# A transformer layer on eight cores: V kept in plain rows and read back strided, later token tiles requested by ScalarE, no half-width V steps, and K and Q weights read twice from their f32 source

## The diff under test

The four half-width V steps are gone: all sixteen V steps have 512 columns, the weights load as whole blocks, and V's weights are arranged for that on the host. V's results are stored as plain rows of 512 columns, and each of the 16 attention tiles reads its v with eight strided transfers in pieces of 256 bytes. Token tiles 8 to 15 are requested on ScalarE's queue instead of SyncE's. The copy w_sc is dropped: units 16 to 31 of K and Q read the f32 weights again. In down, the first weights of quarters 1 and 3 are requested one by one in chunks 4 to 11 in place of two ahead of the loop and six in chunks 1 to 3, and the last store of h moves behind the request of h for chunk 5, with a semaphore of its own.

```diff
-NV = 18
-NS = 50
-
-
-def v_step(s):
-
-    if s < 4:
-        return s % 2, 0, s // 2 * 256, 256
-    return (s - 2, 0, 0, 512) if s < 10 else (s - 10, 1, 0, 512)
+NV = 16
+NS = 48
+
+
+def product_step(s):
+
+    return (s % 8, 0) if s < NV else ((s - NV) % 8, (s - NV) // 16)
...
-X_SLOT = (0, 1, 2, 3, 4, 5, 6, 2, 0, 1, 4, 5, 7, 8, 7, 8)
+X_SLOT = (0, 1, 2, 3, 4, 5, 6, 8, 7, 0, 4, 5, 8, 7, 8, 7)
...
-    w_sc = nc.dram_tensor("w_sc", [16, 128, 4096], BF16)
...
             def store_v(s, q):
-                pair, w, c0, n = v_step(s)
+                w, pair = s // 8, s % 8
                 i, fh = q // 2, q % 2
                 quad = fh * 2 + w
-                h0, h1 = c0 // 128, (c0 + n) // 128
                 e.wait_ge((s_q11, s_q12, s_q21, s_q22)[q], s + 1)
                 e.dma_start(
-                    out=vg_sc.ap()[2 * pair + i][quad * 32:(quad + 1) * 32, :].rearrange(
-                        "(h k) (r d) -> (k r) h d", h=4, r=16)[:, h0:h1, :],
-                    in_=vst[q][:, c0:c0 + n].rearrange(
-                        "p (h d) -> p h d", d=128)).then_inc(s_vst[q], 16)
-
-            e.wait_ge(s_vh[1], 32)
+                    out=vg_sc.ap()[2 * pair + i][:, quad * 512:(quad + 1) * 512],
+                    in_=vst[q][:]).then_inc(s_vst[q], 16)
+
+            e.wait_ge(s_vw[2], 64)
             load_x(2)
-            e.wait_ge(s_vh[3], 32)
+            e.wait_ge(s_vw[1], 64)
             load_x(3)
-            e.wait_ge(s_vw[1], 32)
-            load_x(4)
-            e.wait_ge(s_vw[3], 32)
-            load_x(5)
-            load_x(6)
+            e.wait_ge(s_vw[3], 64)
+            for t in range(4, 8):
+                load_x(t)
             for s in range(NV):
-                store_v(s, 0)
-                if s == 6:
-                    e.wait_ge(s_app, 13)
-                    load_x(14)
-                store_v(s, 3)
-                store_v(s, 1)
-                if s == 6:
-                    e.wait_ge(s_app, 14)
-                    load_x(15)
-                store_v(s, 2)
-                if s == 1:
-                    for t in range(7, 10):
-                        load_x(t)
-                if s == 3:
-                    e.wait_ge(s_vs, 8)
-                    e.wait_ge(s_app, 6)
-                    for t in range(10, 14):
-                        load_x(t)
+                for q in (0, 3, 1, 2):
+                    store_v(s, q)
...
-                e.dma_start(out=vt[i % 2][:], in_=vg_sc.ap()[i]).then_inc(s_av[i % 2], 16)
-
-            def store_unit(n):
-                slot = unit_slot(n)
-                e.wait_ge(s_kw[slot], 32 * unit_loads(n))
-                e.dma_start(out=w_sc.ap()[n], in_=kraw[slot][:]).then_inc(s_wst[slot], 16)
-
-            store_unit(0)
+                for k in range(8):
+                    e.dma_start(
+                        out=vt[i % 2][k:128:8, :].rearrange("p (r d) -> p r d", r=16),
+                        in_=vg_sc.ap()[i][16 * k:16 * (k + 1), :].rearrange(
+                            "r (h d) -> h r d", h=16)).then_inc(s_av[i % 2], 16)
+
             for g in range(8):
...
-                for n in range(4 * g + 1, 4 * g + 5):
-                    if n < 16:
-                        store_unit(n)
...
+                    s_hend if (b, ku) == (1, 31) else s_hst[b], 16)
...
-                    e.wait_ge(s_hst[1], 16 * (4 * c + 3 if c else 32))
+                    e.wait_ge(s_hst[1], 16 * (4 * c + 3 if c else 31))
+                    if c == 0:
+                        e.wait_ge(s_hend, 16)
...
-                            load_bytes(1, 0, 0)
-                            load_bytes(3, 0, 0)
-                            e.wait_ge(s_hst[1], 16 * 31)
-                        store_h(b, pair, (v - 5) // 2 - b)
+                        else:
+                            store_h(b, pair, (v - 5) // 2 - b)
             for j in range(112):
                 if 4 <= j + 3 < 112:
                     wait_chunk_done(j - 1)
                     load_h(j + 3)
-                if 1 <= j < 4:
-                    load_bytes(1, j, 0)
-                    load_bytes(3, j, 0)
+                if j == 2:
+                    store_h(1, 0, 31)
+                if 4 <= j < 12:
+                    load_bytes((1, 3)[j % 2], (j - 4) // 2, 0)
...
-            def load_v_raw(w, q, half=(0, 1)):
-                for i in range(2 * half[0], 2 * half[-1] + 2):
+            def load_v_raw(w, q):
+                for i in range(4):
                     e.dma_start(out=vraw[w][q][:, i * 1024:(i + 1) * 1024],
                                 in_=wv_t[w, q][:, i * 1024:(i + 1) * 1024]).then_inc(
-                        (s_vh if half == (0,) else s_vw)[q], 16)
+                        s_vw[q], 16)
...
-                src = (wk_t, wq_t)[n // 8][n % 8] if n < 16 else w_sc.ap()[n - 16]
+                src = (wk_t, wq_t)[n // 8 % 2][n % 8]
...
-            for half in ((0,), (1,)):
-                for q in (0, 2, 1, 3):
-                    load_v_raw(0, q, half)
+            for q in (0, 2, 1, 3):
+                load_v_raw(0, q)
             e.wait_ge(s_app, NT - 1)
+            load_v_raw(1, 0)
+            e.wait_ge(s_app, NT)
             load_v_raw(1, 1)
-            e.wait_ge(s_app, NT)
-            e.wait_ge(s_mm, done(8, 2))
-            load_v_raw(1, 0)
             e.wait_ge(s_tp, NT)
             load_v_raw(1, 2)
-            e.wait_ge(s_mm, done(9, 1))
+            e.wait_ge(s_mm, done(7, 1))
             load_v_raw(1, 3)
-            e.wait_ge(s_vs, 11)
+            e.wait_ge(s_vs, 7)
             load_unit(0)
-            e.wait_ge(s_mm, done(17, 5))
+            e.wait_ge(s_mm, done(15, 5))
             load_unit(1)
             load_unit(2)
             for n in range(3, 32):
                 e.wait_ge(s_mm, done(NV + n - 2, 3))
                 e.wait_ge(s_ks, 4 * (n - 1))
-                e.wait_ge(s_wst[unit_slot(n)], 16 * unit_loads(min(n - 2, 14 + n % 2)))
-                if n == 16:
-                    e.wait_ge(s_wst[0], 16)
                 load_unit(n)
...
-                v_sum(0, i, (0,))
+            ln_tile(2)
+            ln_negmr(2)
+            v_sum(0, 0)
+            ln_tile(3)
+            ln_negmr(3)
+            v_sum(0, 1)
+            v_sum(0, 2)
+            ln_tile(4)
             t_add(0)
+            v_sum(0, 3)
+            ln_negmr(4)
+            pair_sums(1)
             c22_add(0)
             c12_add(0)
-            for t in range(2, 4):
-                ln_tile(t)
-                ln_negmr(t)
-            pair_sums(1)
-            c11_add(1)
-            t_add(1)
-            v_sum(0, 0, (1,))
-            c22_add(1)
-            c12_add(1)
-            for i in range(1, 4):
-                v_sum(0, i, (1,))
-            c11_add(2)
-            t_add(2)
-            ln_tile(4)
-            c22_add(2)
-            c12_add(2)
-            ln_negmr(4)
-            c11_add(3)
-            t_add(3)
             ln_tile(5)
-            c22_add(3)
-            c12_add(3)
             ln_negmr(5)
-            pair_sums(2)
-            ln_tile(6)
-            c11_add(4)
-            ln_negmr(6)
-            ln_tile(7)
-            t_add(4)
-            ln_negmr(7)
-            ln_tile(8)
-            c22_add(4)
-            c12_add(4)
-            ln_negmr(8)
-            pair_sums(3)
-            ln_tile(9)
-            ln_negmr(9)
-            for s in range(5, NV):
-                ahead = s < 8
+            for s in range(1, NV):
+                ahead = s < 6
                 if ahead:
-                    ln_tile(2 * s)
+                    ln_tile(2 * s + 4)
                 c11_add(s)
                 if ahead:
-                    ln_negmr(2 * s)
-                    ln_tile(2 * s + 1)
-                if s == 10:
+                    ln_negmr(2 * s + 4)
+                    ln_tile(2 * s + 5)
+                if s == 8:
                     v_sum(1, 2)
                     v_sum(1, 3)
                 t_add(s)
                 if ahead:
-                    ln_negmr(2 * s + 1)
-                if s < 9:
-                    pair_sums(s - 1)
-                if s == 9:
+                    ln_negmr(2 * s + 5)
+                if s < 7:
+                    pair_sums(s + 1)
+                if s == 7:
                     v_sum(1, 0)
                     v_sum(1, 1)
                 c22_add(s)
                 c12_add(s)
-                if 14 <= s:
-                    unit_sum(0, s - 14)
+                if 12 <= s:
+                    unit_sum(0, s - 12)
...
-                        ins = e.matmul(out[:, 0:n],
-                                       xf[i // 4][p - 1][:, c * 512 + i % 4 * 128:
-                                                         c * 512 + (i % 4 + 1) * 128],
-                                       vform[w][p - 1].ap().rearrange(
-                                           "p (h c f) -> p c h f", h=2, c=8)[
-                                               :, c, half[0]:half[-1] + 1, :],
```

(148 more changed lines are left out.)

28 lines of the change are left out of this document (7 added, 21 removed).

## The computation

```python
def attn(x):                      # x = layernorm(x)
    q = (x @ wq.T).reshape(b, s, 16, 128)
    k = (x @ wk.T).reshape(b, s, 16, 128)
    v = (x @ wv.T).reshape(b, s, 16, 128)
    q, k = apply_rope(q), apply_rope(k)
    scores = einsum('bshd,bstd->bsht', q, k) / sqrt(128)
    attn = einsum('bsht,bstd->bshd', softmax(scores), v)
    return attn.reshape(b, s, 2048) @ wo.T
def ffn(h):                       # h = layernorm(x); 8-bit weights, one scale per row
    g = h @ Wg.T                  # 2048 -> 8192
    u = h @ Wu.T
    return (silu(g) * u) @ Wd.T   # 8192 -> 2048
x = x + attn(layernorm(x))
x = x + ffn(layernorm(x))
```

## Baseline

| | |
|---|---|
| time, 3 runs | 3382.34, 3517.36, 4008.28 us |
| profiled execution: its time | 3375.28 us |
| its span on the slowest core | 3373.5 us |
| spans of the 8 cores | 3347.8 to 3373.5 us |
| PE busy | 3253.5 us (96%) |
| DVE, ACT, POOL busy | 2006.1, 1095.9, 188.0 us |
| DMA packets | 207506, of which under 512 B 46992 |
| HBM read, written | 329.55 MB, 134.22 MB |
| chain that ended last | PE 91%, DMA 3%, DVE 2% |

### Its profile

The page is one execution under the profiler, slowest core; times in us unless marked ns, Lnnn a source line. Parts: engine busy times, 40 slices in busy tenths (PEclk is TensorE's granted clock), DMA queues, the critical chain, the costliest instruction groups (busy, mean ns, idle before and its releaser), DMA issues.

```text
span 3373.5 us, 50502 instructions; the slowest of 8 cores (3347.8 to 3373.5 us)
## 1 busy us (share of the span) xinstructions
PE 3253.5 (96%) x15778; PEld 1522.5 (45%) x15920; DVE 2006.1 (59%) x3141; ACT 1095.9 (32%) x1858; POOL 188.0 (6%) x204
## 2 busy tenths in 40 slices
PE   4899999999999999999999999999997999999998
PEld 3444444455554444444444444444443444444443
DVE  4633444467778777777777777777775125533255
ACT  3622434356654333333333333433341220010200
POOL 1000001100102000000000000000000011110131
PEclk8789999999999999999999999999999999999999
DMA  8444987656651332233233323332338665875555
GB/s 191 113 83 110 221 199 200 194 151 200 194 157 49 69 63 53 58 69 63 51 60 69 63 49 62 69 63 45 66 63 175 217 203 199 267 233 187 180 195 187
DMA packets 207506, 433.49 MB, mean 128 GB/s; under 512 B 46992, under 2 KB 120848, under 8 KB 198928
## 3 DMA queue, kind: packets, MB, share of 16 engines
q1 hardware_dynamic: 188816, 363.15, 40.9%
q0 software_dynamic: 16128, 50.34, 7.5%
q10 hardware_dynamic: 2304, 16.78, 1.2%
HBM read 329.55 MB, written 134.22 MB: 137 GB/s over the span
## 4 chain that ended last, share of the span: by engine, by line
PE 91%; DMA 3%; DVE 2%; issue 1%; ACT 1%; POOL 0%; SPq 0%; DVEq 0%; POOLq 0%; ACTq 0%
PE ps L1403 45%; PE ps L1431 22%; PE ps L1277 10%; PE ps L1349 6%; PE ps L1258 6%; DMA har<-a_sc 1%; DMA kraw<-wq_t 1%; DMA vraw<-wv_t 1%; DMA xrow<-x_own 0%; PE ps L1302 0%; PE ps L1362 0%; DVE bn L751 0%; PE ps L1212 0%; PE ps L1324 0%; DMA kraw<-wk_t 0%
## 5 line engine op out<-in xcount | busy, mean ns | idle before, releaser
L1403 PE MATMUL ps<-x2q,ws 128*128 128x512 f16 x4096 | 905.9, 379 | 5.2 <-DVE yg L1055 3.5
L1431 PE MATMUL ps<-wdb,har 128*128 128x512 bf16 x3512 | 773.7, 380 | 22.8 <-DMA har<-a_sc 10.7
L1403 PEld LDWEIGHTS ps<-x2q,ws 128*128 128x128 f16 x4096 | 400.6, 98 | 489.2 <-issue 6.6
L1431 PEld LDWEIGHTS ps<-wdb,har 128*128 128x128 bf16 x3584 | 351.1, 98 | 445.3 <-issue 25.4
L1403 PE MATMUL ps<-x2s,wq 128*128 128x512 f16 x2048 | 463.6, 379 | 0.0
L1670 ACT ACTIVATE m<-ps 128x512 f32<-128x512 f32 x256 | 152.6, 597 | 736.3 <-DVE hx L1110 519.0
L1403 PEld LDWEIGHTS ps<-x2s,wq 128*128 128x128 f16 x2048 | 200.4, 98 | 241.7
L1610 ACT ACTIVATE wq<-gu 128x1024 f16<-128x1024 uint8 x264 | 263.2, 1047 | 0.0
L960 DVE SCALAR_TENSOR_TENSOR wdb<-uq,uq 128x2048 bf16<-128x2048 uint8 x48 | 117.1, 2439 | 211.5 <-PE ps L1431 211.5
L1349 PE MATMUL ps<-wo,aT 128*128 128x512 bf16 x992 | 225.0, 379 | 9.2 <-ACT aT L1635 8.2
L1624 ACT ACTIVATE wdb<-uq 128x2048 bf16<-128x2048 uint8 x32 | 61.1, 1909 | 527.8 <-PE ps L1431 527.8
(11 more groups left out here) (116 smaller groups left out, 2988.6 us busy)
## 6 DMA issues: line engine op xcount, KB each, us to landing
har<-a_sc SPq DMA_DIRECT2D x224, 512.0 KB, 5.4
a_sc<-hx SPq DMA_DIRECT2D x63, 896.0 KB, 13.1
gu<-gu_t SPq DMA_DIRECT2D x66, 512.0 KB, 4.3
xrow<-x_own SPq DMA_DIRECT2D x16, 1024.0 KB, 10.1
w_sc<-kraw SPq DMA_DIRECT2D x16, 1024.0 KB, 10.7
kraw<-w_sc POOLq DMA_DIRECT2D x32, 512.0 KB, 5.5
xr<-x_own SPq DMA_DIRECT2D x16, 1024.0 KB, 7.7
y_sc<-xr ACTq DMA_DIRECT2D x16, 1024.0 KB, 3.9
```

What stands on the lines that cost most here:

```text
L1403: ins = e.matmul(gu_bank(kb, b, p), lhs[:, c * 128:(c + 1) * 128], x2[:, c * 512:(c + 1) * 512], start=(c == 0), stop=(c == 7))
L1431: ins = e.matmul(bank(tt), har[j % 4][:, (tt // 4) * 2048 + cc * 512 + (tt % 4) * 128: (tt // 4) * 2048 + cc * 512 + (tt % 4 + 1) * 128], ...
```

## Timing with the edit

Change in run time: -0.64%.

The kernel became a little faster: the ratio to the kernel before is 0.9936, with a 95% interval from 0.9915 to 0.9957. The profiled execution took 3348.68 us where that of before took 3375.28 us.

A forecast was written before the change was run, and what follows sets the result against it. PE was taken to bound the kernel nearly everywhere; -25 (V) + 5 (K and Q) + 5 (attention) - 10 (down) = -25 us took 3382 us to 3357 us, with a range of 3310 to 3420 us.

The forecast's parts named there:

- the 25 us that it was given: V stage: 15 us less idle time and about 10 us from a denser start at a higher clock, -25 us.
- Less idle time in V: V stage: late token tiles no longer queue behind V stores waiting for results, 15 us less idle time of PE.
- 10 us more for the clock: V stage: a denser start at a higher PE clock, about 10 us gained.
- The stores in 256-byte pieces as a hindrance: V stage: token tiles queue behind V stores in 256-byte pieces; large stores were part of the -25 us.
- K and Q: +5 us predicted: K and Q: sixteen units load 10.7 us instead of 5.5 us twice, mostly hidden; +5 us.
- the worry about the output projection's loads: K and Q: output projection's weights ride in the same queue, up to two blocks per unit; behind the +5 us.
- the missing stores were taken to be worth nothing in the first half: K and Q, first sixteen units: saved copies help where PE hardly waits; no gain was put on it.
- Attention: +5 us predicted: Attention: each v load becomes 2048 pieces of 256 bytes, one tile ahead, mostly hidden; +5 us.
- the forecast's 6 us more of DMA work per tile: Attention: estimated extra DMA work for each tile's v load in pieces, mostly hidden behind tiles of about 19 us.
- The strongest way to a slower kernel: Attention and late units: full DMA queues, PE waits some 3 us each, +96 us, 3443 us; over 2% slower given 0.08.
- Down: -10 us predicted: Start of down: spreading weight requests and the last store removes about half of 19 us idle, -10 us.

## Afterwards

### Why the prediction was right, and which of its terms were off

**The total.** The prediction was 3357 us from 3382 us, 25 us less. The ratio of 0.9936 is 21.6 us less. The main cause is the V stage: 12.0 us of the 19.7 us that the median core gained, 286.9 to 274.9 us. Down gave 6.6 us and K and Q 3.3 us; attention took 2.2 us back. That the total came within 4 us of the forecast is luck in part: V gained 13 us less than the 25 us that it was given and down 3.4 us less than its 10, while K and Q came out 8.3 us and attention 2.8 us better than forecast. How large the gain is, is known no better than to a few microseconds: run again later, the kernel before took 3366.9 us (median), which is 18 us more than the 3348.9 us of the kernel after.

**The main cause.** Somewhat more than half of the V stage's gain came from giving up the half-width steps. With V's layout and the token tiles' queue put back, and only those steps missing, the V stage took 279.6 us, which is 7.3 of the 12.0 us (6.0 of 10.7 us against a kernel with the same V stage as before in which no core lost more than 13.1 us to the clock, at 285.6 us). Width is not what they cost: a matmul of 256 columns took about 108 ns where one of 512 took 215.6 ns, at most 0.3 us over all 224. They let PE begin early only to stop again and again: before, PE waited 8 times for token tiles and its granted clock was 0.82 from 80 to 120 us; after, it waited 4 times, just as long in all (40.6 us against 38.5 us on the cores compared), and the clock there was 0.99. The time lost to the clock in the stage fell from 11.2 to 6.3 us. The Trainium skill ("TensorE: Matmul & The Clock Gate", "What's actually happening") says that PE's clock is gated by how busy PE has recently been; the trace agrees, with 0.82 where PE was busy for 26.6 of the 40 us and 0.99 where it was busy for 39.8 of them.

Part of these stops came from V's own stores. A step's results go to a buffer that must first be free of the step before, and a narrow step, seven products of 0.87 us, is over sooner than its store. Two pieces of the chain that ended last in the kernel before, core 5, and VectorE's instruction behind the second:

```profile
48.10 9.60 DMA vg_sc<-vst
64.34 10.85 DMA vg_sc<-vst
```

```profile
75.29 0.42 DVE L815 TENSOR_TENSOR vst<-u,ps 128x256 bf16<-128x256 f32 x1 [4.65 <-DMA vg_sc<-vst]
```

Each store came right behind three 1 MB token tiles on the same queue and took about 10 us to land. VectorE idled 4.65 us for the second, the statistics of the next token tile came after that in its program, and PE then stood 6.8 us at 82 us. In the kernel before VectorE and ScalarE waited 6.9 to 15.1 us per core for V stores; in the kernel after seven cores waited for none and one 3.2 us. How much of the V stage hangs on these waits no run shows by itself, and none separates the short steps from the order of work and of the first eight tile requests that changed with them.

**Less idle time in V: the term that was sized wrongly.** The prediction took 15 us of idle time away, because token tiles would no longer wait behind V stores, and 10 us more for the clock. Idle time fell from 58.6 to 55.7 us only, and the time lost to the clock by 4.9 us, half of what was forecast. V's weights and the first token tiles come in at a DMA share of 0.97 and 0.98 up to 40 us in the two kernels, and PE is left idle for 48 us of the first 80 after the change and 39 us before it (core 5 of each); most of the stage's idle time lies there, ahead of the late tiles, whose queue was changed. The new queue together with the new layout took 4.7 us off the stage (279.6 to 274.9 us), and idle time with it (60.4 to 55.7 us); the missing steps took off none. The Trainium skill ("DMA: Bandwidth & Descriptors", "Issuing engines are not separate DMA queues") says that a transfer started by another engine runs on the same 16 DMA engines and saves the time of issue only. Here it saved waiting as well: with the late tiles back behind the V stores on SyncE's queue the V stage took 277.8 us instead of 274.9 us, and PE idled 3.0 us more. The request for token tile 8 stood behind stores that wait for results and went out 3.0 us later (72.9 against 69.9 us), as the prediction had it. It went the other way too, which the prediction did not have: the next V store, behind four tile reads on its queue, took 15.3 us to land instead of 11.0 us. The prediction counted nothing for the narrow matmuls, rightly as far as their width goes.

**The stores in 256-byte pieces as a hindrance.** The size of the pieces was nearly no reason. With V's layout alone put back the V stage took 275.3 us against 274.9 us, and with the tiles on SyncE's queue as well 279.6 us against 277.8 us. The issue lists show why, core 5 of the kernel with V's layout put back and then of the kernel after:

```profile
vg_sc<-vst SPq DMA_DIRECT2D x64, 128.0 KB, 2.5
```

```profile
vg_sc<-vst SPq DMA_DIRECT2D x64, 128.0 KB, 2.4
```

A store of 128 KB landed in 2.5 us in pieces of 256 bytes and in 2.4 us in rows of 1 KB (medians). The Trainium skill ("DMA: Bandwidth & Descriptors", "Specifications") wants 512 bytes or more per piece for full rate. In these medians it hardly shows; for the first V store of the second step, issued at 75 us among the tile reads, it does, with 12.9 us against 11.0 us (medians of the cores). And in each of the two kernels with V's layout put back one core of eight needed 291 us for the V stage, with a V store of 26 and 28 us in the chain that ended last, which happened on no core of the kernel after (277.9 us at most); whether the small pieces cause that, no run shows. As said above, V's stores did hinder before, but by their place behind the token tiles and ahead of the next narrow step.

**K and Q: +5 us predicted, -3.3 us on the median core, nothing on the slowest.** The mechanism, more reads that mostly hide, was right, and so was the worry about the output projection's loads; the step that was off is that the missing stores were taken to be worth nothing in the first half, where PE was said hardly to wait. In the kernel before PE lost 1.7 to 6.2 us in the first 216 us of the stage; in the kernel after it lost 0 to 1.1 us there and 0.9 to 5.3 us in the second part. With the copy given up alone, K and Q took 390.1 us on the median core and up to 396.5 us, against 392.2 and 394.3 us, and the whole kernel was 0.19% slower (interval 0.01 to 0.38%). The new loss on the cores that lost most is a single wait. In core 5 of the kernel after, first the chain that ended last, then ScalarE's wait in the same place:

```profile
573.00 0.60 ACT u L1403
573.60 6.31 another core or an unknown queue
```

```profile
ACT kst L1427 <- DMA k_sc<-kst: 6.4, 1, 6.4
```

ScalarE must not fill K's buffer before K's last store has left it. That store was issued at 524.4 us and landed at 579.9 us, and ScalarE went on at 580.0 us, with PE behind it. The three cores that idled 4.3 us or more in the second part of the stage (0, 3 and 5) all have this wait. In the kernel before the four stores of that buffer landed 4 to 7 us after they were issued on this core, in the kernel after 20 to 56 us. Over the whole stage the stores of K took 14.4 us to land, against 6.8 us before, and the weights of the output projection, loaded at the same time, 16.8 us against 9.6 us:

```profile
wo<-woT POOLq DMA_DIRECT2D x16, 512.0 KB, 16.8
k_sc<-kst SPq DMA_DIRECT2D x16, 512.0 KB, 14.4
```

**Attention: +5 us predicted, +2.2 us measured.** The 2048 pieces per tile hide, as forecast, and the forecast's 6 us more of DMA work per tile is a figure that no row stands behind: each of the eight requests landed in 2.4 us, and the DMA share of the stage was 0.62 after 0.64. With the plain read put back the stage took 312.6 us against 313.7 us, so about 1 us is the strided read's; the other 1 us stays open. The strongest way to a slower kernel, full DMA queues and some 3 us of wait per tile and per late unit, did not come about, though at a DMA share of 1.0 late K and Q had the beginning of it.

**Down: -10 us predicted, -6.6 us measured.** The mechanism was right: with the old requests alone put back down took 798.0 us against 790.0 us. About half of the 19 us of idle time was to go; PE's idle time in the first 60 us of down fell from 17 us to 13 us on the median core, and two cores came down to 5 us.

**The profiled core.** The prediction read the clock from the slowest core of the kernel before, where it was 0.88 between 140 and 320 us. That was two cores' own: cores 2 and 3 had it, and lost 37 us of the V stage to the clock, the other six 9 to 13 us, and so did all eight cores of the kernel with only the copy given up, whose V stage is the same.

### What to carry to other kernels

Splitting the first steps so that work can begin on half of the data gains nothing when the next inputs are not there: the idle time only moves, comes in more pieces, and PE pays with a lower clock behind each of them. A step that is over sooner than its own store lands makes the next one wait for the buffer, and a store lands late behind large reads on the same queue: 15.3 us against 11.0 us here. A copy that saves later reads is judged by where the transfers fall, stage half by stage half: taking it away moved a wait of up to 6 us from the first half to the second, where it was the stores of K that landed late. And where the metric is the slowest of eight cores, read every stage on all of them, since the slowest one may have a clock of its own, and a gain on the median core need not reach the time.

### What the hardware showed that was not expected

In the profiled execution of the kernel before, two cores of die 0 held a granted clock of about 0.81 through the V stage while the two others of that die did not. First core 0 and then core 3, windows 120 to 160 us and 160 to 270 us:

```profile
120.00:160.00 40.00, 36.15 (x225) 18.39 (x224) 26.11 (x48) 27.41 (x36) 2.12 (x4) 1.00 0.45 105
160.00:270.00 110.00, 107.58 (x515) 49.21 (x514) 35.62 (x45) 23.85 (x38) 7.43 (x14) 0.98 0.45 82
```

```profile
120.00:160.00 40.00, 40.00 (x212) 19.49 (x210) 25.90 (x47) 26.88 (x35) 2.12 (x4) 0.81 0.38 96
160.00:270.00 110.00, 110.00 (x461) 47.55 (x459) 32.13 (x40) 22.42 (x35) 7.43 (x14) 0.84 0.44 81
```

The Trainium skill ("TensorE: Matmul & The Clock Gate", "Seeing it yourself") tells of a limiter that takes a whole die to 13/16 of the clock, 0.8125, once three of its cores run dense matmuls. The value is that of the trace; that it takes the whole die is not, since cores 0 and 1 kept 0.98 to 1.00 in the same windows. What set it off in this execution stays open.
